# Stage change of a two-layer graph network on eight cores: another order of the last group's work, a weight split at another place, and the next stage's adjacency loaded and masked first

## The chip, the cores and the metric

One Trainium2 chip, all eight cores, each with 16 of the 128 graphs. A core has TensorE (PE), VectorE (DVE), ScalarE (ACT), GpSimd (POOL) and SyncE (SP, which here issues the loads and stores). The time is device microseconds of the slowest core. Before the change the median of three runs is 351.63 us (351.63 to 351.95).

## The reference

Each graph has 128 nodes with 384 features. Two attention layers follow each other, both on `h = relu(layernorm(x))`, both added to x:

```python
# layer 0, twice (l = 0, 1)
u = u_left * adj_tri + u_left * diag_mask + u_right * swapaxes(adj_tri, 1, 2)   # u_* = h @ (h W_*).T / sqrt(H)
delta = exp(u) * adj
ctx = (delta / sum(delta)) @ (h W_lin + b_lin)
h = relu(layer_norm(ctx) * a + b)
# layer 1
p = softmax(h @ h.T / sqrt(H));  delta = p * adjacency;  attn = delta / sum(delta)
ctx = attn_left @ h_left + diag * h_self + attn_right @ h_right
o = relu((ctx - mu) / sqrt(var + eps) * gamma + beta)
```

## The kernel before

A core works its 16 graphs in 4 groups of 4 (`G = 4`). All matrix products are made of three: each fp32 operand is split into a high part in fp32r (an ACT cast) and a low part (the difference, on DVE or POOL), and `split_product` adds high x high, high x low and low x high. There are two phases, `l0_phase` (both layers of the first network, A and B) and `l1_phase` (the second network), one block of instructions each; between them all engines meet.

In `l0_phase` the list `order` (lines 160 to 185) sets PE's order by hand: for each group `turn` (12 transposes of the normalised input into three banks), `project` (six products into `pt`), `values`, `scores`, `context`. The order in which ACT, DVE and POOL serve it is written out by hand too, and an engine does its instructions strictly in that order. The last steps belong to group LAST of layer B, beside `("turn", A, groups)`, which already turns the first group of the second network: its parts land in `ht_split`. `weights_high(n)` (ACT, line 510) and `weights_low(n)` (DVE, line 681) split the n-th weight; 6, 7 and 8 are the second network's. `last_scores` masks and sums two graphs' scores on DVE, `last_exponential` is ACT's, `last_mask_exp` DVE's, `last_e_high` ACT's, `last_e_low` DVE's. `turned` (ACT, line 446) and `turned_low` (DVE, line 624) make the two parts of a chunk. `last_values_low` (DVE, line 704) makes the low part of the fourth value, the other three are POOL's (line 906). PE's last two contexts need the second `last_e_low`, its last one also `last_values_low`.

In `l1_phase`, iteration 0 has work left over from the first network: `before_c`, the last but one group of layer B, is normalised by ACT (line 1317, "centring"), multiplied by a and moved by b on POOL (`before_times_a`, line 1626, `before_plus_b`, line 1633), and added to x on DVE (line 1483, "residual on xres"). The semaphore `before_step` counts these: 2 after POOL's bias, 3 after the centring of all four graphs, 4 and 5 after POOL's two steps, 6 after DVE's sum. The tail (`tail_c`, the last group of layer B) is scaled on ACT (line 1336) and follows later. POOL's masks (line 1701) make two triangles of the loaded adjacency, which DVE multiplies with the exponentials (`masked`, lines 1433 and 1434). POOL then makes the low parts of the left values (line 1694), the inverse of the next group's deviation (`front_inverse`, lines 1647, 1638, 1640, 1642), and the low parts of the right values. ACT's `centre(FRONT, ...)` (line 1306) needs this inverse, and PE's transposes (line 1272), which stand ahead of the contexts in PE's order, need the centred xin. The next group's scores (line 1235) need the low parts of the transposed chunks (DVE, line 1492). PE works through left, right and self values (lines 1223 to 1225) of four graphs each, then transposes and contexts.

Of the kernel before, what the change touches and what calls it, by code (L numbers as in the profile page):

```python
# [34 lines left out]
G = 4  # L35
A, B = 0, 1
# [15 lines left out]
def l0_phase(nc, kept, x, adj, adj_t, w_left, w_right, w_lin_t, b_lin, ln_cols, ln_a1, ln_b1, l1_consts, l1_weights, adj_diag, x2):  # L52
# [10 lines left out]
    with ExitStack() as ctx:  # L63
# [105 lines left out]
        for t in range(1, groups):  # L169
# [9 lines left out]
            else:  # L179
# [1 line left out]
                          ("values", B, t - 1, (0,)), ("scores", B, t - 1, ()), ("turn", B, t, ()),  # L181
                          ("values", B, t - 1, (1, 2, 3))]
        order += [("project", B, LAST, HALVES[0]), ("context", B, LAST - 1, ()), ("project", B, LAST, HALVES[1]),
                  ("values", B, LAST, (0,)), ("turn", A, groups, ()), ("scores", B, LAST, ()),
                  ("values", B, LAST, (1, 2, 3)), ("context", B, LAST, ())]


# [247 lines left out]

        @block.scalar
        def _(act):
            def turned(s, g):


                for k in range(KC):
                    bank, full, empty, use = bank_of("ht", s, g, k)

                    act.wait_ge(full, use)
                    affine = {} if s == A else {"scale": cols[:, 0, k:k + 1], "bias": cols[:, 1, k:k + 1]}
                    hi = act.activation(ht_hi[set_of(s, g)][:, k, :], bank[:], ACT.Relu, **affine)
                    if s == A:
                        hi.then_inc(ht_hi_ready, 1)
                    else:
                        act.activation(ht[set_of(s, g)][:, k, :], bank[:], ACT.Relu, **affine).then_inc(empty, 1)  # L450
# [9 lines left out]
            def val_high(s, g, graphs):  # L460
                for i in graphs:
                    _, _, empty, use = bank_of("val", s, g, i)

                    act.wait_ge(empty, use)
                    act.copy(val_hi[:, i, 0:H], val[:, i, :]).then_inc(val_hi_ready[s], 1)  # L465
# [11 lines left out]
            def last_exponential(half):  # L477

                two = slice(2 * half, 2 * half + 2)

                act.wait_ge(scores_summed[B], LAST + half + 1)
                act.activation(eu[:, two], eu[:, two], ACT.Exp, scale=1.0 / TEMPER).then_inc(exp_ready[B], 1)

            def last_e_high(half):
                two = slice(2 * half, 2 * half + 2)

                act.wait_ge(e_ready[B], LAST + half + 1)
                act.copy(eu_hi[:, two], eu[:, two]).then_inc(e_hi_ready[B], 1)

            def context_out(s, g):  # L490
                if s == B and 1 <= g < LAST:

                    act.wait_ge(x2_ready, g)
                for i in range(G):
                    bank, full, empty, use = bank_of("ctx", s, g, i)

                    act.wait_ge(full, use)
                    act.copy(c[A if g == LAST else s][:, i, :], bank[:, 0:HV]).then_inc(empty, 1)
# [8 lines left out]
            def weights_high(n):  # L507

                act.wait_ge(*loaded_of(n))
                act.copy(weight_hi(n), staging[n]).then_inc(w_hi_ready, 1)  # L510
# [62 lines left out]
            for j in ALL:  # L573
                pt_high(B, LAST, (j,))
                if j in (0, 1):
                    weights_high(6 + j)
                elif j == KC - 1:
                    context_out(B, LAST - 1)
                elif j == KC:
                    context_scale(B, LAST - 1)  # L580
            weights_high(8)
            val_high(B, LAST, (0,))
            turned(A, groups)
            last_exponential(0)
            last_e_high(0)
            val_high(B, LAST, (1,))
            last_exponential(1)
            val_high(B, LAST, (2,))
            last_e_high(1)
            val_high(B, LAST, (3,))  # L590
            context_out(B, LAST)

        @block.vector
        def _(dve):
# [83 lines left out]
            def weights_low(n):  # L678

                dve.wait_ge(w_hi_ready, weights_done(n))  # L680
                dve.tensor_tensor(weight_lo(n), staging[n], weight_hi(n).bitcast(F32), ALU.subtract).then_inc(w_ready, 1)
# [156 lines left out]
            for j in ALL:  # L838
                pt_low(B, LAST, (j,))
                if j in (0, 1):  # L840
                    weights_low(6 + j)
                elif j == KC - 1:
                    inverse_sums(B, LAST - 1)
            values_out(B, LAST, (0,))
            moments(B, LAST - 1, c[B], c_scaled[B])
            weights_low(8)
            last_scores(0)
            turned_low(A, groups, (0,))
            last_mask_exp(0)
            turned_low(A, groups, (1,))  # L850
            last_e_low(0)
            values_out(B, LAST, (1,))
            last_scores(1)
            values_out(B, LAST, (2,))
            last_mask_exp(1)
            values_out(B, LAST, (3,))
            last_e_low(1)
            last_values_low()
            turned_low(A, groups, (2,))

        @block.gpsimd
        def _(pool):
# [123 lines left out]
def l1_phase(nc, kept, x, x2, adj_t, out):  # L986
# [11 lines left out]
    with ExitStack() as ctx:  # L998
# [158 lines left out]
        @block.sync  # L1157
        def _(sp):
            def iteration(t):
                if t < groups - 2:  # L1160
                    if t >= 1:

                        wait_front(sp, t - 1)
                    sp.dma_start(xin[:], x_g[t + 1]).then_inc(x_loaded, 16)
                if t == 0:
                    sp.dma_start(adj_tr[:], adj_t_g[0]).then_inc(adj_loaded, 16)
                if t < groups - 1:

                    sp.wait_ge(masks_ready, t + 1)
                    sp.dma_start(adj_tr[:], adj_t_g[t + 1]).then_inc(adj_loaded, 16)  # L1170
                if t == 0:

                    sp.wait_ge(before_step, 6)
                    sp.dma_start(x_g[groups - 2], tail_x[:]).then_inc(x2_stored, 16)

                    sp.wait_ge(x2_stored, 16 * (groups - 1))
                    sp.dma_start(tail_x[:], l0_x_g[groups - 1]).then_inc(tail_loaded, 16)
                if t == groups - 1:

                    wait_front(sp, t - 1)  # L1180
                    sp.dma_start(xin[:], x_g[t - 1]).then_inc(x_loaded, 16)
                if t >= 2:

                    sp.wait_ge(out_ready, t - 1)
                    sp.dma_start(out_g[t - 2], xres[:]).then_inc(out_stored, 16)

                    sp.wait_ge(out_stored, 16 * (t - 1))
                if 1 <= t < groups - 1:
                    sp.dma_start(xres[:], x_g[t - 1]).then_inc(xres_loaded, 16)

            for t in range(groups):
                iteration(t)

            sp.wait_ge(out_ready, groups - 1)
            sp.dma_start(out_g[groups - 2][:, 0:G - 1], xin[:, 0:G - 1, :]).then_inc(out_stored, 16)
            for i in range(G - 2):

                sp.wait_ge(last_ready, i + 1)
                sp.dma_start(out[(groups - 1) * G + i], tail_x[:, i, :]).then_inc(last_stored, 16)

            sp.wait_ge(last_ready, G - 1)
            sp.dma_start(out[(groups - 1) * G - 1], xin[:, G - 1, :]).then_inc(last_stored, 16)

            sp.wait_ge(last_final, 1)
            sp.dma_start(out[n_graphs - 2], tail_x[:, G - 2, :]).then_inc(last_stored, 16)

            sp.wait_ge(out_stored, 16 * (groups - 1))
            sp.wait_ge(last_stored, 16 * G)
# [86 lines left out]
        def _(act):  # L1295
# [6 lines left out]
            def centre(n, g, src, z_buf):  # L1302

                act.wait_ge(inv_ready[n], g + 1)
                for i in range(G):
                    z = act.activation(z_buf[:, i, 0:H], src[:, i, 0:H], ACT.Identity, scale=inv[n][:, 3, i:i + 1],  # L1306
                                       bias=inv[n][:, 2, i:i + 1])
                    if i == G - 1 or (n == END and g == groups - 2):
                        z.then_inc(z_ready[n], 1)

            def iteration(t):
                table = jobs(t)
                if t == 0:

                    act.wait_ge(before_step, 2)
                    for i in range(G):
                        z = act.activation(before_c[:, i, 0:H], before_c[:, i, 0:H], ACT.Identity,
                                           scale=before_inv[:, 3, i:i + 1], bias=before_inv[:, 2, i:i + 1])
                    z.then_inc(before_step, 1)
                for half in range(2):  # L1320
                    bank, full, _, use = bank_of(("u", half), table)

# [7 lines left out]
                    ex = act.activation(e[:, i, :], e[:, i, :], ACT.Exp, scale=SCALE, accum_out=z_sum[:, t % 2, i:i + 1])  # L1330
                ex.then_inc(e_ready, 1)
                if t == 0:

                    act.wait_ge(tail_rsum_step, 2)
                    for i in range(G):
                        divided = act.activation(tail_c[:, i, 0:H], tail_c[:, i, 0:H], ACT.Copy, scale=tail_rsum[:, 1, i:i + 1])
                    divided.then_inc(tail_divided, 1)
# [277 lines left out]
        def _(pool):  # L1615
# [157 lines left out]
                before_add()  # L1773

            before_bias()
            before_times_a()

            pool.wait_ge(consts_set, 1)
            masks(0)
            before_plus_b()  # L1780
            for t in range(groups - 1):
                iteration(t)
# [81 lines left out]
```

## Time and profile before

| | us |
|---|---|
| median of 3 runs | 351.63 |
| the profiled execution | 351.5 |
| its span on the slowest core (2) | 349.8 |
| spans of the eight cores | 348.6 to 349.8 |
| PE busy | 328.8 (94%) |
| DVE busy | 268.5 (77%) |
| POOL busy | 215.4 (62%) |
| ACT busy | 168.9 (48%) |

The granted TensorE clock is 0.986 to 0.990 of full speed on all cores, as a mean. A span runs from a core's first to its last instruction. In the timelines an instruction's idle time is in brackets, with what ended it; rows that follow each other on one engine and line are merged (x4), and starts overlap the end of the instruction before, so that an operation's cost in a row of many is the row's length over its count.

### The profile page before, as it was taken

To read this page: it belongs to the slowest core of one execution; us is meant where nothing else is said; L and a number is where in the kernel's file an instruction comes from. 1 tells how busy PE (TensorE), PEld (TensorE's weight loads), DVE (VectorE), ACT (ScalarE), POOL (GpSimd) and SP (SyncE) were. 2 spreads that over 40 slices of the span, in tenths; PEclk is the share of its full clock that TensorE was granted. 3 is DMA by queue.
4 is the path that set the end of the run, shared out by engine and by line. 5 is a ranking of instruction groups with operands and counts; after the bars stand their busy time and mean duration, and the time that the engine had idled before them with its cause. 6 is when DMAs were issued, how large, how long until landed. Compare 5 with 4: busy or idle time off the path is not lost. (4 is left out here: it accounts for less than half of the span.)

```text
span 349.8 us, 5271 instructions; the slowest of 8 cores (348.6 to 349.8 us)
## 1 busy us (share of the span) xinstructions
PE 328.8 (94%) x1893; PEld 303.4 (87%) x1893; DVE 268.5 (77%) x572; ACT 168.9 (48%) x329; POOL 215.4 (62%) x252
## 2 busy tenths in 40 slices
PE   7999999999999999999999999899999999998860
PEld 7789889889889889889888989799989999997860
DVE  4778766657457667847778777939999889999997
ACT  2636464545348344448462595575407606717120
POOL 4025662503820993805976524459958998998984
PEclk9999999999999999999999999999999999999995
DMA  7982360100640000077000561041273000260213
GB/s 170 269 244 56 106 196 3 52 8 3 145 120 1 0 2 0 34 190 203 34 1 2 150 188 40 0 122 30 91 185 118 25 7 1 93 180 0 92 67 113
DMA packets 26570, 29.19 MB, mean 83 GB/s; under 512 B 1328, under 2 KB 26288, under 8 KB 26544
## 3 DMA queue, kind: packets, MB, share of 16 engines
q1 hardware_dynamic: 26400, 28.65, 28.7%
q8 instruction: 15, 0.25, 0.3%
q10 hardware_dynamic: 144, 0.20, 0.2%
q14 instruction: 11, 0.09, 0.1%
HBM read 23.34 MB, written 5.51 MB: 82 GB/s over the span
## 5 line engine op out<-in xcount | busy, mean ns | idle before, releaser
L636 DVE TENSOR_TENSOR pt_lo<-pp,pt_hi 128x512 fp32r<-128x512 f32 x48 | 32.6, 685 | 30.2 <-ACT pt_hi L458 30.2
L906 POOL TENSOR_TENSOR val_lo<-val,val_hi 128x384 fp32r<-128x384 f32 x31 | 30.2, 981 | 37.3 <-ACT val_hi L465 36.7
L458 ACT CAST pt_hi<-pp 128x512 fp32r<-128x512 f32 x48 | 28.1, 586 | 51.7 <-PE pp L354 51.7
L1223 PE MATMUL l_pq<-kept_w_hi,ht_split 128*128 128x384 f32 x144 | 49.3, 342 | 0.7 <-DVE l_val L1393 0.6
L1225 PE MATMUL l_pq<-kept_w_hi,ht_split 128*128 128x384 f32 x144 | 48.4, 336 | 0.0
L1224 PE MATMUL l_pq<-kept_w_lo,ht_split 128*128 128x384 f32 x144 | 48.4, 336 | 0.0
L1694 POOL TENSOR_TENSOR l_val_lo<-l_val,l_val_hi 128x384 fp32r<-128x384 f32 x32 | 32.6, 1044 | 2.6 <-ACT l_val_hi L1300 2.6
L465 ACT CAST val_hi<-val 128x384 fp32r<-128x384 f32 x32 | 16.1, 513 | 32.7 <-DVE val L649 32.5
L1223 PEld LDWEIGHTS l_pq<-kept_w_hi,ht_split 128*128 128x128 f32 x144 | 27.1, 188 | 2.0 <-DVE l_val L1393 2.0
L1224 PEld LDWEIGHTS l_pq<-kept_w_lo,ht_split 128*128 128x128 f32 x144 | 27.1, 188 | 0.0
L1225 PEld LDWEIGHTS l_pq<-kept_w_hi,ht_split 128*128 128x128 f32 x144 | 27.1, 188 | 0.0
L879 POOL TENSOR_TENSOR m_right<-adj_n,after 128x512 f32<-128x512 f32 x8 | 11.3, 1407 | 23.5 <-DMA adj_n<-in_adj 23.5
L914 POOL TENSOR_TENSOR eu<-um 128x512 f32<-128x512 f32 x7 | 10.0, 1432 | 24.7 <-DVE um L661 24.7
L649 DVE TENSOR_TENSOR val<-pq,bias 128x384 f32<-128x384 f32 x32 | 16.9, 550 | 6.7 <-PE pq L354 6.7
L352 PE MATMUL pp<-ht_hi_a,kept_w_hi 128*128 128x512 f32 x54 | 21.3, 394 | 0.0
L354 PE MATMUL pp<-ht_hi_a,kept_w_lo 128*128 128x512 f32 x54 | 21.3, 394 | 0.0
L353 PE MATMUL pp<-ht_lo_a,kept_w_hi 128*128 128x512 f32 x54 | 21.3, 394 | 0.0
L353 PE MATMUL pp<-ht_split,w_hi 128*128 128x512 f32 x54 | 21.1, 390 | 0.0
L354 PE MATMUL pp<-ht_split,w_lo 128*128 128x512 f32 x54 | 21.1, 390 | 0.0
L1300 ACT CAST l_val_hi<-l_val 128x384 fp32r<-128x384 f32 x32 | 14.8, 510 | 12.9 <-DVE l_val L1393 12.9
L352 PE MATMUL pp<-ht_split,w_hi 128*128 128x512 f32 x54 | 21.0, 389 | 0.0
L1393 DVE TENSOR_TENSOR l_val<-l_pq,l_bias 128x384 f32<-128x384 f32 x32 | 16.3, 544 | 2.9 <-PE l_pq L1225 2.9
(232 smaller groups left out, 1055.2 us busy)
## 6 DMA issues: line engine op xcount, KB each, us to landing
xres<-in_x SPq DMA_DIRECT2D x4, 768.0 KB, 6.2
xin<-x_scratch SPq DMA_DIRECT2D x4, 768.0 KB, 7.0
xin<-in_x SPq DMA_DIRECT2D x3, 768.0 KB, 9.0
x_scratch<-xres SPq DMA_DIRECT2D x3, 768.0 KB, 4.0
adj_tr<-in_adj_t SPq DMA_DIRECT2D x8, 256.0 KB, 5.4
adj_n<-in_adj SPq DMA_DIRECT2D x8, 256.0 KB, 7.0
l_xres<-x_scratch SPq DMA_DIRECT2D x2, 768.0 KB, 7.9
out<-l_xres SPq DMA_DIRECT2D x2, 768.0 KB, 4.4
```

The source lines that it names most:

```text
L352: pe.matmul(out, l_hi, r_hi, start=(n == 0), stop=False)
L353: pe.matmul(out, l_hi, r_lo, start=False, stop=False)
L354: mm = pe.matmul(out, l_lo, r_hi, start=False, stop=(n == last))
L458: act.copy(pt_hi[:, m, w, :], bank[:]).then_inc(pt_hi_ready[s], 1)
L636: dve.tensor_tensor(pt_lo[:, m, w, :], bank[:], pt_hi[:, m, w, :].bitcast(F32), ALU.subtract).then_inc(empty, 1)
L649: dve.tensor_tensor(val[:, i, :], bank[:, 0:H], bias[:, s, :], ALU.add).then_inc(empty, 1)
L906: pool.tensor_tensor(val_lo[:, i, 0:H], val[:, i, :], val_hi[:, i, 0:H].bitcast(F32), ALU.subtract).then_inc(val_lo_ready[s], 1)
L1223: pe.matmul(out_ap, l_hi, r_hi, start=(n == 0), stop=False)
L1224: pe.matmul(out_ap, l_hi, r_lo, start=False, stop=False)
L1225: mm = pe.matmul(out_ap, l_lo, r_hi, start=False, stop=(n == last))
L1393: dve.tensor_tensor(out_buf[:, i, 0:H], bank[:, 0:H], bias[:, w, :], ALU.add).then_inc(empty, 1)
L1694: pool.tensor_tensor(val_lo[w][:, i, 0:H], val[w][:, i, :], val_hi[w][:, i, 0:H].bitcast(F32), ALU.subtract).then_inc(val_lo_ready, 1)
```

## The change

- PE's order at the end of the first phase: values of graph 0, scores, turn (before: values, turn, scores).
- The split of the ninth weight (n = 8) moves from behind the last projections to the third (ACT) and fourth (DVE) of them.
- ACT and DVE do both halves' scores, exponentials and masks one after the other, and the turned chunks alternate with the rest.
- Second phase: SP issues the adjacency's load ahead of xin's; POOL makes the masks ahead of `before_times_a`; ACT centres two graphs of `before_c` before and two behind the exponentials.

```diff
-                  ("values", B, LAST, (0,)), ("turn", A, groups, ()), ("scores", B, LAST, ()),
+                  ("values", B, LAST, (0,)), ("scores", B, LAST, ()), ("turn", A, groups, ()),
...
         @block.scalar
-            def turned(s, g):
-                for k in range(KC):
+            def turned(s, g, chunks=range(KC)):
+                for k in chunks:
...
                 elif j == KC - 1:
                     context_out(B, LAST - 1)
+                    weights_high(8)
                 elif j == KC:
                     context_scale(B, LAST - 1)
-            weights_high(8)
             val_high(B, LAST, (0,))
-            turned(A, groups)
             last_exponential(0)
+            last_exponential(1)
             last_e_high(0)
-            val_high(B, LAST, (1,))
-            last_exponential(1)
-            val_high(B, LAST, (2,))
+            turned(A, groups, (0,))
             last_e_high(1)
-            val_high(B, LAST, (3,))
+            turned(A, groups, (1, 2))
+            val_high(B, LAST, (1, 2, 3))
             context_out(B, LAST)
...
         @block.vector
                 elif j == KC - 1:
                     inverse_sums(B, LAST - 1)
+                elif j == KC:
+                    weights_low(8)
             values_out(B, LAST, (0,))
             moments(B, LAST - 1, c[B], c_scaled[B])
-            weights_low(8)
             last_scores(0)
+            last_scores(1)
+            last_mask_exp(0)
+            last_mask_exp(1)
+            last_e_low(0)
+            last_e_low(1)
             turned_low(A, groups, (0,))
-            last_mask_exp(0)
+            values_out(B, LAST, (1,))
             turned_low(A, groups, (1,))
-            last_e_low(0)
-            values_out(B, LAST, (1,))
-            last_scores(1)
             values_out(B, LAST, (2,))
-            last_mask_exp(1)
+            turned_low(A, groups, (2,))
             values_out(B, LAST, (3,))
-            last_e_low(1)
             last_values_low()
-            turned_low(A, groups, (2,))
...
         @block.sync      (second phase)
+                if t == 0:
+                    sp.dma_start(adj_tr[:], adj_t_g[0]).then_inc(adj_loaded, 16)
                 if t < groups - 2:
                     if t >= 1:
                         wait_front(sp, t - 1)
                     sp.dma_start(xin[:], x_g[t + 1]).then_inc(x_loaded, 16)
-                if t == 0:
-                    sp.dma_start(adj_tr[:], adj_t_g[0]).then_inc(adj_loaded, 16)
...
         @block.scalar    (second phase)
+            def before_centre(graphs):
+                for i in graphs:
+                    z = act.activation(before_c[:, i, 0:H], before_c[:, i, 0:H], ACT.Identity,
+                                       scale=before_inv[:, 3, i:i + 1], bias=before_inv[:, 2, i:i + 1])
+                return z
...
                     act.wait_ge(before_step, 2)
-                    for i in range(G):
-                        z = act.activation(...)
-                    z.then_inc(before_step, 1)
+                    before_centre((0, 1))
...
                 ex.then_inc(e_ready, 1)
                 if t == 0:
+                    before_centre((2, 3)).then_inc(before_step, 1)
                     act.wait_ge(tail_rsum_step, 2)
...
         @block.gpsimd    (second phase)
             before_bias()
-            before_times_a()
             pool.wait_ge(consts_set, 1)
             masks(0)
+            before_times_a()
             before_plus_b()
```

## Rows read from the trace of the kernel before

**Rows 1.** The page: its head and one row of its costliest groups.

```profile
span 349.8 us, 5271 instructions; the slowest of 8 cores (348.6 to 349.8 us)
...
L465 ACT CAST val_hi<-val 128x384 fp32r<-128x384 f32 x32 | 16.1, 513 | 32.7 <-DVE val L649 32.5
```

**Rows 2.** Chain of waits at the second phase's start: start, length, what.

```profile
228.13 6.75 DMA l_adj_tr<-in_adj_t
...
235.01 1.24 POOL l_m_lr L1701 x2
236.34 1.43 DVE l_et L1433
```

**Rows 3.** Timeline of PE: start, length, instruction, idle before it.

```profile
212.88 1.47 PE L343 MATMUL pp<-ident,xin 128*128 128x128 f32 x12
214.11 0.36 PE L352 MATMUL pq<-pt_hi,ht_hi_a 128*128 128x256 f32 x1
...
225.60 0.45 PE L352 MATMUL pq<-val_hi,eu_hi 128*128 128x386 f32 x1 [1.17 <-DVE eu_lo L726]
...
227.75 1.67 PE L1235 MATMUL l_pp<-ht_split 128*128 128x256 f32 x12 [0.83 <-PEq L63]
...
249.73 1.53 PE L1272 MATMUL l_pp<-ident,xin 128*128 128x128 f32 x12 [0.43 <-ACT xin L1306]
...
256.33 1.67 PE L1235 MATMUL l_pp<-ht_split 128*128 128x256 f32 x12 [0.59 <-DVE ht_split L1492]
```

**Rows 4.** Stretches: busy us of PE, PEld, DVE, ACT, POOL; clock, DMA share, GB/s.

```profile
256.30:282.80 26.50, 26.47 (x163) 26.43 (x164) 23.72 (x58) 12.98 (x30) 21.64 (x31) 1.00 0.33 100
```

**Rows 5.** Timeline of ACT.

```profile
228.25 2.51 ACT L1317 ACTIVATE c<-c,inv_b 128x384 f32<-128x384 f32 x4 [0.81 <-POOL inv_b L1620]
...
233.85 2.12 ACT L1336 ACTIVATE c<-c,l_tail_rsum 128x384 f32<-128x384 f32 x4
...
247.17 2.51 ACT L1306 ACTIVATE xin<-xin,l_inv 128x384 f32<-128x384 f32 x4 [2.49 <-POOL l_inv L1642]
```

**Rows 6.** Timeline of POOL.

```profile
219.64 1.02 POOL L906 TENSOR_TENSOR val_lo<-val,val_hi 128x384 fp32r<-128x384 f32 x1
...
230.84 3.63 POOL L1626 TENSOR_TENSOR c<-c,a 128x384 f32<-128x384 f32 x4 [2.62 <-ACT c L1317]
...
236.20 4.54 POOL L1633 TENSOR_TENSOR c<-c,b 128x384 f32<-128x384 f32 x4
240.69 3.64 POOL L1694 TENSOR_TENSOR l_val_lo<-l_val,l_val_hi 128x384 fp32r<-128x384 f32 x4
244.29 1.19 POOL L1647 TENSOR_TENSOR l_inv<-l_mv,num 128x4 f32<-128x4 f32 x1
```

**Rows 7.** Timeline of DVE.

```profile
215.81 1.33 DVE L681 TENSOR_TENSOR kept_w_lo<-ht_a,kept_w_hi 128x1152 fp32r<-128x1152 f32 x1
...
218.19 0.68 DVE L624 SCALAR_TENSOR_TENSOR ht_split<-pp,ht_split 128x512 fp32r<-128x512 f32 x1
...
242.21 1.92 DVE L1393 TENSOR_TENSOR l_val<-l_pq,l_bias 128x384 f32<-128x384 f32 x4
244.05 1.37 DVE L1447 TENSOR_TENSOR l_et_lo<-l_et,l_et_hi 128x1024 fp32r<-128x1024 f32 x1
...
247.67 2.05 DVE L1483 SCALAR_TENSOR_TENSOR xres<-c,xres 128x1536 f32<-128x1536 f32 x1
...
265.05 0.69 DVE L1433 TENSOR_TENSOR l_et<-l_e,l_m_lr 128x512 f32<-128x512 f32 x1 [0.29 <-ACT l_e L1330]
```

**Rows 8.** DMA view, 236 to 240 us: issue, size, us to landing.

```profile
l_adj_tr<-in_adj_t SPq DMA_DIRECT2D x1, 256.0 KB, 2.4
```

**Rows 9.** Stretches at the trace's start and end, columns as in rows 4.

```profile
2.00:2.50 0.50, 0.50 (x4) 0.50 (x3) 0.00 (x0) 0.08 (x1) 0.06 (x1) 1.00 0.78 200
...
5.00:5.50 0.50, 0.50 (x7) 0.50 (x6) 0.24 (x2) 0.00 (x0) 0.44 (x1) 1.00 1.11 141
...
342.50:343.00 0.50, 0.00 (x0) 0.00 (x0) 0.50 (x2) 0.00 (x0) 0.47 (x1) 0.50 0.23 80
```

More of the change, by code:

```diff
@@ L1315, in iteration @@
                     act.wait_ge(before_step, 2)
-                    for i in range(G):
-                        z = act.activation(before_c[:, i, 0:H], before_c[:, i, 0:H], ACT.Identity,
-                                           scale=before_inv[:, 3, i:i + 1], bias=before_inv[:, 2, i:i + 1])
-                    z.then_inc(before_step, 1)
+                    before_centre((0, 1))
                 for half in range(2):
```

## The prediction

> **What bounds the kernel now.** I took the profiled execution: span 349.8 us, reported time 351.5 us, so 1.7 us lie around the span [rows 1]; the median of the runs shown is 351.63 us, 0.1 us above it. The page gives PE 94% of the span, so a microsecond in which PE stands still is nearly always a microsecond of the end. I then read the chain of waits around the stage change. It enters the second stage through the load of the adjacency (issued 228.13, 6.75 us), POOL's masks (235.01 to 236.25) and DVE's two masked products (first start 236.34) [rows 2], and from there stays on DVE until PE starts the next group's scores at 256.33, which waited 0.59 us for DVE's last low part [rows 3]. From there PE is busy 26.47 of the next 26.50 us [rows 4]. So whatever moves the start at 256.33 moves the end.
>
> The chain follows only the latest releaser. PE's timeline shows a second line that ends almost as late: the transposes at 249.73 waited 0.43 us for ACT's centring of xin [rows 3], which started at 247.17 when POOL's inverse came [rows 5]. POOL was busy without a pause from 230.84 to there: times a (230.84, 3.63 us), masks, plus b (236.20, 4.54), four value lows (240.69, 3.64), the inverse from 244.29 [rows 6]. POOL's queue is in program order, so what is late at its head is late at its end. This second line, not the chain's, is what I think decides.
>
> **Part 1, the end of the first stage.** The PE order scores, turn, values costs PE nothing: the twelve transposes (212.88) and the 36 score matmuls (214.11) change places [rows 3]. Scores need the last projection's low part; the turn covered that wait, and DVE is done with it just before PE needs it, so I take nothing, at most 0.1. The scores' start moves by 1.23 us, 214.11 to 212.9, their second half is complete at about 217.5 (4.4 us of matmuls and the pipe). The ninth weight's split (DVE 1.33 us at 215.81 [rows 7], ACT about as long) moves among the projections, where both engines wait for PE between two banks; PE needs each bank only three projections later. I take nothing for it, bounds 0 and +0.3.
>
> DVE then works off: second half masked and summed 1.2 (217.5 to 218.7), exponential 0.5 on ACT, mask 0.4 (219.6). The two low parts of e meet POOL's value low at 219.64, 1.02 us long [rows 6], and end near 221.2. Three chunk lows at 0.6 (one row: 0.68 with its latency) and three values at 0.48 (1.92 for four) [rows 7] follow in the new alternation, 3.25 us: 224.45. ACT's cast of the fourth value takes 0.5 [rows 1], DVE's last value low, as wide as a value, 0.6 with the semaphore: 225.6. The fourth context, three matmuls and the pipe, 0.8: 226.4. Before, PE's last two contexts started when the second e low came (225.60, after 1.17 us idle) and took six matmuls and the pipe, 1.3, to 226.9 [rows 3]. Gain 0.5 us. Bounds: 0 (the new order puts the fourth value's low as late as the old) and 1.2 (the whole idle of 1.17 goes). The barrier follows the last context's copy, so the second stage starts 0.5 earlier. **Term: -0.5.** Below I keep the old clock, with the stage's first instructions at 227.7.
>
> **Part 2, the adjacency first.** The same load, alone on the queue, landed 2.4 us after issue later in the trace [rows 8]. Issued at 227.7 it lands near 230.2, at the latest with the old 6.75 us at 234.5. Masks take 1.24: ready at 231.5. xin lands near 235, and is first read after DVE's fourth left value at about 236.9, so its later place in the queue costs nothing; SP's other loads wait for much later events. The masked products now wait for ACT's exponentials alone. These end where ACT's next work starts, 233.85 [rows 5]. So the products start at 234.0 instead of 236.34, and without POOL's plus b beside them they take 0.69 each (as at 265.05) and not 1.43 [rows 2, 7]. DVE is 3.7 us earlier at that point, but is then held by PE's right values: the fourth is copied out by 243.1, against 244.1 before (242.21 + 1.92 [rows 7]). On DVE's line that leaves 1.0 us, of which PE can use the 0.59 it waited.
>
> **Part 3, ACT's centring of before_c in two halves, and POOL.** Before, ACT centred four graphs from 228.25, 2.51 us, and POOL's times a began when it was done [rows 5, 6]. Now two come first, 1.26 us, which lets ACT copy the cross scores earlier. But DVE's sums start only after the first left value (231.0), which stays, so the exponentials still end at 233.85. The other two graphs follow them: 233.85 + 1.26 = 235.11. The semaphore that times a waits for is given only there, for all four. Times a starts at 235.2, not 230.84: 4.35 us late. What was in between, the masks and a wait, is already done (1.77 us), and plus b loses its meeting with the masked products (4.54 - 3.63 = 0.9). Step by step: 235.2 + 3.63 + 3.63 + 3.64 = 246.1 for the end of the four value lows, against 244.29 [rows 6]. That is the least: +1.8 us.
>
> Two meetings with DVE come on top. DVE's low part of the masked exponentials (1.37 us at 244.05, then beside POOL's small operation [rows 7]) is now due at 243.1, inside the value lows. The nearest row for such a meeting is plus b against two masked products: POOL lost 0.9 us. I take 1.0: 247.1. DVE's residual on xres (2.05 us at 247.67 [rows 7]) follows the tail moments and is due at 246.8, so it falls on the inverse instead of the right values. The inverse took 2.9 us before (244.29 to 247.17), 1.0 of which was its first operation standing 1.19 us beside DVE [rows 6]: 1.9 bare. For the residual I take 1.4 of its 2.05, as it was timed beside POOL's work and some of it may fall behind the inverse: 247.1 + 1.9 + 1.4 = 250.4, 3.2 us later than 247.17. Bounds for both meetings together: 0 and 3.4 (1.37 + 2.05, both operations in full), I take 2.4.
>
> The Trainium skill, "SBUF — State Buffer", section "Who interferes with whom", says that a VectorE operation with two SBUF inputs and a GpSimd one exclude each other for the whole instruction. By that rule the first meeting costs POOL about 1.1 and not 0.9, and the sum would be 0.1 to 0.2 higher. The rows at 236 agree in kind: both engines stretch there.
>
> **Where it lands.** ACT centres xin in 2.51 us [rows 5], so PE's transposes start at 250.4 + 2.55 = 252.95 instead of 249.73. From there transposes and contexts took 6.0 us until PE was dry (256.33 - 0.59 - 249.73 [rows 3]); started without a wait, the scores need not see the pipe's 0.2. So they start at 252.95 + 5.8 = 258.75 instead of 256.33; DVE's lows, due near 256, no longer decide. The shift is +2.4. Bounds, from those of the meetings: 0 and +3.4. **Term: +2.4.** Nothing later gives it back: until 282.8 PE has no wait, and the third and fourth groups hang on PE's last contexts.
>
> **PE's clock.** PE was dry at 249.30 (249.73 - 0.43 [rows 3]); now it is from there, or a little earlier, until 252.95, some 4 us. At the end of the trace, where PE has nothing left to do, the granted clock falls to 0.50, that is 1.2 instead of 2.4 GHz [rows 9]. So it may fall in this gap too. The price of coming back, by the nearest rows: at the very start 4 transposes pass in half a microsecond, by 5.0 us 7 do [rows 9], though the clock is shown as 1.00 in both; from the first transpose to the quick pace some 1.3 us are lost. Bounds 0 and 5.5 (all transposes and contexts at half speed). I take half of 1.3, since PE may come just through. **Term: +0.6.** The Trainium skill, "TensorE: Matmul & The Clock Gate", section "Part 1: The HAM clock gate", says that an idle PE is put at half clock and needs sustained work to get back. By it the whole 1.3 would be due, 354.7 us (half of the forecast's chance, and inside its own range); the rows of the end agree with the fall, none here shows it inside a gap of 4 us.
>
> **Sum.** 351.5 - 0.5 + 2.4 + 0.6 = 354.0 us, 0.7% above before.
>
> **Rivals.** (a) DVE's line decides, as the chain says, and POOL's delay is hidden: PE saves its 0.59 wait and 0.2 of small waits on top of the 0.5: 350.2. For it: the chain of waits names no POOL arithmetic behind the masks. Against: PE waited 0.43 us for POOL's line already, and (a) holds only if the inverse comes by about 247.2, while the queue's least is 246.1 + 1.9 = 248.0. Chance 0.15, for an error in my reading of where ACT's second half falls.
> (b) The first stage gains its full 1.2 and the meetings fall apart, the late centring costing 0 to 1.5: 350.3 to 351.8, say 351.2. For it: which engine goes first decides each meeting. Chance 0.18.
> (c) The clock falls on the slowest core and stays down over transposes and contexts: 5.5 in place of 0.6, 358.9. Chance 0.05. It decides where the clock is down when the transposes start and PE's work after them doesn't bring it back.
> (d) The change does not do what it says, because the load first in the queue is no faster (6.75 us): masks at 235.7; then plus and times a are late all the same. The time is that of the forecast, since POOL waits for masks before times a, +0.5. It is in the forecast's share.
>
> **How the numbers follow.** The forecast has 0.62, its own range 352.3 to 356 (the shift from +1.5 to +3.4, the clock 0 to 1.3, the first stage -1.0 to 0). I put 0.2% (0.7 us) as what can be told from no change. Slower: forecast 0.62 and (c) 0.05, 0.67. Same: most of (b), 0.17. Faster: (a) and the rest of (b), 0.16. The range 350.9 to 356.0 leaves out (a) and (c).
>
> **What would show it.** Right: times a starts 7.5 us after the stage's first instruction (3.1 before), ACT's centring of xin 22.7 us after it (19.4 before), an idle of 3 to 4.5 us before the transposes named for ACT's xin; masked products at 0.69 us starting 6.3 after (8.6 before). First stage: no idle of 1.17 for the e low, but a wait before the fourth context. Wrong: transposes without a wait, or the scores still released by DVE's lows; then (a). A clock below 1.0 in the stretch of the contexts shows the clock term.

## The result and the profile after

The changed kernel takes 356.77 us (median of four runs, 356.52 to 356.98), the kernel before 351.79 us beside it: 5.0 us more, a ratio of 1.0139 with a 95% interval of 1.0126 to 1.0151. The prediction had the sign and most of the mechanism; its 354.0 us is 2.8 us too low, and the time lies 0.8 us above its range.

The head of the page, its clock line in 40 slices, and its chain of waits by engine:

```profile
span 355.1 us, 5271 instructions; the slowest of 8 cores (353.3 to 355.1 us)
...
PEclk9999999999999999999999999999789999999996
...
PE 14%; DVE 10%; POOL 6%; ACT 3%; issue 2%; DVEq 0%; POOLq 0%
```

Before, DVE led that chain with 15% and the load of the adjacency stood in it. Now there is no load in it and POOL has 6% instead of 2%. The clock line has a dent in the middle that it didn't have before.

The chain itself, from the exponentials of the second stage's first iteration to PE's transposes (start, length, what):

```profile
233.72 0.70 ACT l_e L1333 x4
234.41 1.21 ACT c L1313 x2
235.70 3.66 POOL c L1630 x4
239.42 3.63 POOL c L1637 x4
243.06 4.58 POOL l_val_lo L1698 x4
247.63 1.69 POOL l_inv L1651
...
251.09 2.51 ACT xin L1306 x4
253.65 2.82 PE l_pp L1272 x12
```

This is the line that the prediction put in place of the chain's: ACT's second half of the centring, times a, plus b, the value lows, the inverse, the centring of xin. The timeline of PE in the same stretch:

```profile
228.28 1.67 PE L1235 MATMUL l_pp<-ht_split 128*128 128x256 f32 x12 [0.83 <-PEq L63]
...
253.65 2.82 PE L1272 MATMUL l_pp<-ident,xin 128*128 128x128 f32 x12 [4.53 <-ACT xin L1306]
...
262.06 1.60 PE L1235 MATMUL l_pp<-ht_split 128*128 128x256 f32 x12
```

All these rows are of core 2, the slowest in both profiles. Counted from the stage's first score matmul, the transposes come at 25.37 us, before at 21.98 [rows 3]: 3.4 us later. The next scores come at 33.8 us, before at 28.6: 5.2 us later. So 1.8 us more are lost behind the transposes, although a wait of 0.59 us for DVE has gone. The stretches show why (columns as in rows 4):

```profile
250.00:251.00 1.00, 0.00 (x0) 0.00 (x0) 1.00 (x6) 0.00 (x0) 0.84 (x3) 1.00 0.82 301
...
252.00:253.00 1.00, 0.00 (x0) 0.00 (x0) 1.00 (x5) 1.00 (x3) 1.00 (x3) 0.95 0.33 115
253.00:254.00 1.00, 0.35 (x2) 0.36 (x3) 0.50 (x3) 0.59 (x1) 1.00 (x2) 0.50 0.00 0
...
258.00:259.00 1.00, 1.00 (x5) 1.00 (x4) 0.46 (x1) 0.00 (x0) 0.52 (x1) 0.50 0.06 9
259.00:260.00 1.00, 1.00 (x6) 1.00 (x5) 0.16 (x1) 0.00 (x0) 0.00 (x0) 0.64 0.82 126
260.00:261.00 1.00, 1.00 (x7) 1.00 (x6) 0.62 (x1) 0.00 (x0) 0.00 (x0) 1.00 1.10 364
```

PE stands still, near the end of the gap the granted clock falls from 1.00 to 0.50 (2.4 to 1.2 GHz), and it is back only at about 259.7, six microseconds of PE's work later. The twelve transposes take 2.82 us instead of 1.53. On all eight cores they take 2.40 to 2.82 us, where before they took 1.53 on each. The clock comes back at different times, at 256.8 on core 1 and at 259.8 on core 2, so that transposes and contexts together take from 7.0 us (cores 1 and 7) to 8.4 (core 2).

POOL's own rows, and then DVE's, show the two meetings at the sizes they were given:

```profile
239.42 3.63 POOL L1637 TENSOR_TENSOR c<-c,b 128x384 f32<-128x384 f32 x4
243.01 4.62 POOL L1698 TENSOR_TENSOR l_val_lo<-l_val,l_val_hi 128x384 fp32r<-128x384 f32 x4
247.59 1.72 POOL L1651 TENSOR_TENSOR l_inv<-l_mv,num 128x4 f32<-128x4 f32 x1
249.39 1.02 POOL L1642 TENSOR_TENSOR l_inv<-l_inv,num 128x4 f32<-128x4 f32 x1
...
243.39 1.72 DVE L1451 TENSOR_TENSOR l_et_lo<-l_et,l_et_hi 128x1024 fp32r<-128x1024 f32 x1
...
247.36 1.89 DVE L1487 SCALAR_TENSOR_TENSOR xres<-c,xres 128x1536 f32<-128x1536 f32 x1
```

Plus b runs undisturbed at 3.63 (4.54 before [rows 6]); the value lows take 4.62 instead of 3.64, as DVE's low part (243.39) falls among them; and the first step of the inverse, four columns wide, takes 1.72 beside DVE's residual (247.36).

### The profile page after: what moved, and what is told of

Same layout as the page of the kernel before. It is cut to its first block and busy times, and to the rows that moved or that the text cites. A ratio compares the mean times of both kernels' runs of the same rounds, so it can differ in the third digit from the quotient of the medians.

```text
span 355.1 us, 5271 instructions; the slowest of 8 cores (353.3 to 355.1 us)
## 1 busy us (share of the span) xinstructions
PE 331.9 (93%) x1893; PEld 307.8 (87%) x1893; DVE 266.3 (75%) x572; ACT 168.9 (48%) x329; POOL 214.5 (60%) x252
## 5 line engine op out<-in xcount | busy, mean ns | idle before, releaser
L458 ACT CAST pt_hi<-pp 128x512 fp32r<-128x512 f32 x48 | 28.3, 589 | 51.1 <-PE pp L354 51.1
L879 POOL TENSOR_TENSOR m_right<-adj_n,after 128x512 f32<-128x512 f32 x8 | 12.1, 1513 | 24.2 <-DMA adj_n<-in_adj 24.2
```

The lines of the kernel that those rows point to most:

```text
L458: act.copy(pt_hi[:, m, w, :], bank[:]).then_inc(pt_hi_ready[s], 1)
```

## The experiments

**Theories.** P: PE waits for POOL's queue, which starts late because ACT gives the semaphore for times a behind the exponentials. C: on top of that the low clock after the gap costs PE about 2.6 us. Rival Q: the new order of the loads, or the first stage, does the harm.

**1. The centring whole again.** The changed kernel, with one part undone:

```diff
-                    before_centre((0, 1))
+                    for i in range(G):
+                        z = act.activation(before_c[:, i, 0:H], before_c[:, i, 0:H], ACT.Identity,
+                                           scale=before_inv[:, 3, i:i + 1], bias=before_inv[:, 2, i:i + 1])
+                    z.then_inc(before_step, 1)
...
-                    before_centre((2, 3)).then_inc(before_step, 1)
```

> The changed kernel with one part undone: ACT centres all four graphs of before_c ahead of the exponentials again, and gives the semaphore there. Theory P (POOL's queue starts late because ACT gives it the semaphore late): times a starts about 4.1 us after the stage's first instruction (7.4 in the changed kernel, 3.1 before), the wait of PE ahead of the transposes shrinks from 4.5 us to under 1.5, the clock stays at 1.00, and the time is 351.3 to 352.6. Rival Q (the first stage's order or the loads' order does the harm, POOL's start doesn't matter): the time stays at 356 or more.

Measured: 355.09 us as the median, but from 351.54 to 355.76 over nine runs; ratio 1.0061 (1.0032 to 1.0090). Neither theory had that. The cores differ: in the profiled run their spans are 348.2, 350.7, 353.8, 348.5, 350.0, 350.4, 349.7 and 351.6 us. POOL's timelines of two cores, first core 0, whose stage began at 227.18:

```profile
229.93 1.22 POOL L1701 TENSOR_SCALAR_AFFINE_SELECT l_m_lr<-l_adj_tr 128x512 f32<-128x512 f32 x2 [2.28 <-DMA l_adj_tr<-in_adj_t]
231.11 4.09 POOL L1626 TENSOR_TENSOR c<-c,a 128x384 f32<-128x384 f32 x4
235.28 3.98 POOL L1633 TENSOR_TENSOR c<-c,b 128x384 f32<-128x384 f32 x4
239.21 3.65 POOL L1694 TENSOR_TENSOR l_val_lo<-l_val,l_val_hi 128x384 fp32r<-128x384 f32 x4
```

and core 2 (228.22), with its transposes on PE:

```profile
233.56 1.22 POOL L1701 TENSOR_SCALAR_AFFINE_SELECT l_m_lr<-l_adj_tr 128x512 f32<-128x512 f32 x2 [4.88 <-DMA l_adj_tr<-in_adj_t]
234.75 4.56 POOL L1626 TENSOR_TENSOR c<-c,a 128x384 f32<-128x384 f32 x4
239.39 3.64 POOL L1633 TENSOR_TENSOR c<-c,b 128x384 f32<-128x384 f32 x4
242.99 4.61 POOL L1694 TENSOR_TENSOR l_val_lo<-l_val,l_val_hi 128x384 fp32r<-128x384 f32 x4
...
253.61 2.30 PE L1272 MATMUL l_pp<-ident,xin 128*128 128x128 f32 x12 [4.19 <-ACT xin L1306]
```

With the masks at the head of POOL's queue the whole queue waits for the load, and the load, though first on its queue, lands anywhere from 2.7 to 5.3 us after the stage's start. Where times a starts within 4.3 us of the stage's start (cores 0, 3, 6) PE waits 0.2 us or nothing for the transposes, and the span is 348.2 to 349.7. From 4.45 us on (cores 4, 7, 5, 1, 2) it waits 2.1 to 4.2 us. There is a step between 4.26 us (core 6: a wait of 0.20) and 4.45 us (core 4: 2.11): 0.2 us more at the head become 1.9 at the transposes, since the value lows now meet DVE's low part (4.68 against 3.63), and the inverse meets the residual in its last step (1.69 against 0.20), where on core 6 only its first step is long (1.19 against 0.20). That step agrees with P's meetings. And a second way to a late POOL was found, which I had only as a range: the landing.

**2. The first stage alone.** The kernel before with the parts of the change in `l0_phase` (PE's order, `weights_high(8)` and `weights_low(8)` among the projections, the new orders of ACT and DVE).

> The kernel before with only the first stage's part of the change (order scores, turn, values; ninth weight's split; the orders of ACT and DVE). Reading of the changed kernel's trace: the fourth context starts no earlier, since POOL's low parts of the values come later; 0.0 to 0.3 us slower than before, 351.7 to 352.1. Rival (the prediction's term): 0.5 us faster, 351.2 to 351.4.

Measured: 352.01 us, ratio 1.0001 (0.9993 to 1.0010). No gain and no loss; the term of -0.5 is wrong. PE's contexts in it:

```profile
224.94 0.41 PE L352 MATMUL pq<-val_hi,eu_hi 128*128 128x386 f32 x1 [0.29 <-issue]
...
226.14 0.41 PE L352 MATMUL pq<-val_hi,eu_hi 128*128 128x386 f32 x1 [0.43 <-issue]
```

The one idle of 1.17 us for the second low part of e is gone, and smaller ones stand there instead. The profile names no engine for them, but each ends 0.1 us after one of POOL's low parts of the values (at 224.84 and 226.04).

**3. The adjacency first alone.** The kernel before, with SP's two loads exchanged and POOL's masks ahead of times a.

> The kernel before with only the adjacency loaded first by SP and masked first by POOL. Theory P: POOL's times a starts about 1 us later than before, which its later meetings with DVE decide; DVE's line is earlier; 351.0 to 352.3. Rival (the chain of waits was right): DVE's line decides, and PE gets its 0.6 us: 350.8 to 351.2. Under Q (the loads' order does the harm): 354 or more.

Measured: 355.24 us, ratio 1.0081 (1.0061 to 1.0102). The spans run from 348.8 to 353.8 us: P's explanation holds on the cores whose PE starts the stage at full pace, but its time was too low, since it took the landing at 2.4 us. On cores 2, 4 and 5 the stage's first scores take 2.8 to 2.9 us instead of 1.67 (experiment 6 shows the same), so PE itself comes later and has no wait, on core 4 with times a at 4.94 us. Core 6, with times a 3.90 us after the stage's start, has no wait at the transposes; core 7, with 6.35, waits:

```profile
253.61 2.40 PE L1272 MATMUL l_pp<-ident,xin 128*128 128x128 f32 x12 [4.02 <-ACT xin L1306]
260.82 1.60 PE L1235 MATMUL l_pp<-ht_split 128*128 128x256 f32 x12
```

So Q is half right: the masks' new place alone makes the kernel slower. It does so by P's path, as experiments 5, 6 and 8 show.

**4. PE kept busy in the gap.** The changed kernel with

```diff
             def transposes(t, table):
+                if t == 0:
+                    warm_bank = bank_of(("ht", 0), table)[0]
+                    for _ in range(36):
+                        pe.transpose(warm_bank[:, 0:P], ident[:], ident[:])
```

> The changed kernel with 36 more transposes of the identity on PE just ahead of its wait for the centred xin in the first iteration (they write a bank that the real transposes then overwrite; about 4.0 us of work in a gap of 4.5). Theory C (the low clock after the gap costs PE 2.6 us): the clock stays at 1.00, transposes and contexts take 5.9 instead of 8.4 us, and the time is 353.8 to 354.6. Rival (the low clock is hidden, since PE's contexts wait for value lows anyway): no change, 356.4 to 357.

Measured: 354.45 us, ratio 1.0067 (1.0054 to 1.0080), 2.3 us less than the changed kernel (2.5 when each is set against the kernel before that ran beside it, 351.79 and 351.96), for 36 useless transposes. C holds, with 2.3 instead of 2.6. The granted clock stays at 1.00 on all eight cores. PE's timeline:

```profile
253.96 1.53 PE L1276 MATMUL l_pp<-ident,xin 128*128 128x128 f32 x12 [0.60 <-ACT xin L1310]
259.56 1.59 PE L1235 MATMUL l_pp<-ht_split 128*128 128x256 f32 x12
```

The transposes come as late as in the changed kernel (25.36 us after the stage's start), but at 1.53 us, and the next scores follow 5.6 us after their start, on every core, instead of 7.0 to 8.4. So the low clock cost 1.4 us on one core and 2.8 on another. What is left against the kernel before, 2.5 us, is P's share.

**5. The inverse ahead of the left value lows.** The changed kernel, on POOL in the first iteration:

```diff
             def iteration(t):
+                if t == 0:
+                    front_inverse(t)
                 for i in range(G):
                     value_low(LEFT, i, t)
-                front_inverse(t)
+                if t > 0:
+                    front_inverse(t)
```

> The changed kernel with one move on POOL: in the second stage's first iteration the inverse for xin's centring comes ahead of the four left value lows, not behind them. Times a still starts 7.4 us after the stage's first instruction. Theory P (PE waited for POOL's queue ahead of the inverse, and that is all): the inverse ends 4 to 5 us earlier, PE waits under 0.5 us for the transposes, the clock stays at 1.00, and the time is 350.9 to 352.3; contexts may wait a little for the right value lows. Rival (the late centring of before_c hurts in another way, by the value lows that the contexts need): the wait moves to the contexts and the time is 354 or more.

Measured: 351.81 us, ratio 1.0004 (0.9996 to 1.0013), all cores within 0.6 us. Five microseconds are gone by moving four small operations. POOL starts times a as late as before, but xin's centring no longer stands behind its value lows:

```profile
235.85 3.65 POOL L1630 TENSOR_TENSOR c<-c,a 128x384 f32<-128x384 f32 x4 [3.17 <-ACT c L1313]
239.59 3.62 POOL L1637 TENSOR_TENSOR c<-c,b 128x384 f32<-128x384 f32 x4
243.17 0.20 POOL L1651 TENSOR_TENSOR l_inv<-l_mv,num 128x4 f32<-128x4 f32 x1
```

PE's transposes have no wait (20.7 us after the stage's start). The next scores come at 28.2 us, and again wait 0.61 us for DVE's low part. Before they came at 28.6 on core 2, whose load landed last, but at 28.0 to 28.3 on the other seven, so the early masked products leave PE 0.4 us on that core and next to nothing elsewhere. A context waits 0.68 us on the way; the profile names no engine for it, and that it is for the value lows, now behind the inverse, is likely but not shown.

**6. The same on the adjacency-first kernel** (experiment 3 with the inverse ahead).

> The kernel before with the adjacency loaded and masked first, and the inverse ahead of the left value lows. If the cores on which the load lands late are slow only because POOL's queue stands behind it ahead of the inverse, all cores now agree within 1 us, and the time is 350.8 to 351.5. Rival (a late landing costs PE whatever POOL's order is): single cores still 2 to 5 us longer, 353 to 355.

Measured: 352.38 us, ratio 1.0014 (1.0004 to 1.0024). Of the 3.3 us that experiment 3 lost (355.24 against 351.96 beside it) all but half a microsecond is back. The expected 350.8 to 351.5 was missed, and the cores agree within 2.0 us, not 1 (348.9 to 350.9). On core 7, the slowest, there is no wait at the transposes, but the stage's first twelve score matmuls show 2.82 us instead of 1.67:

```profile
226.00 0.44 PE L352 MATMUL pq<-val_hi,eu_hi 128*128 128x386 f32 x1 [1.18 <-DVE eu_lo L726]
228.16 2.82 PE L1235 MATMUL l_pp<-ht_split 128*128 128x256 f32 x12 [0.83 <-PEq L63]
250.36 1.47 PE L1272 MATMUL l_pp<-ident,xin 128*128 128x128 f32 x12
```

So PE runs slowly there right after the two short waits at the stage change, 1.18 and 0.83 us: the granted clock falls to 0.50 at 228.3 and is back at 231.7. Core 1 shows the same, and so do three cores in experiment 3 and one in experiment 7. Why it does so on some cores and not on others stays open; in the kernel before, with the same two waits, no core shows it in its profiled run.

**7. The split centring alone.** The kernel before with only ACT's centring in two halves.

> The kernel before with only ACT's centring of before_c split, two graphs behind the exponentials. Theory P: times a starts 7.4 us after the stage's first instruction, the masks stand behind it, PE waits 4 us or more ahead of the transposes, the clock falls, 356.5 to 359. Rival (only the loads' new order does harm): 351.5 to 352.5.

Measured: 357.05 us, ratio 1.0147 (1.0132 to 1.0162). The size was expected, the place was not. The masks stand behind times a here, so the masked products start at 240.86, DVE copies values out late, and PE runs out of banks for values:

```profile
240.86 1.41 DVE L1437 TENSOR_TENSOR l_et<-l_e,l_m_lr 128x512 f32<-128x512 f32 x1 [6.46 <-POOL l_m_lr L1705]
...
244.06 0.69 PE L1223 MATMUL l_pq<-kept_w_hi,ht_split 128*128 128x384 f32 x1 [4.04 <-DVE l_val L1397]
```

There is no wait ahead of the transposes. The clock falls here too, to 0.50 from 243.4 to 250.3 on this core. In these two kernels a POOL queue that starts 4.3 us late costs about the same, though a different product of it is the first to be missed.

**8. The loads exchanged alone.** The kernel before with only SP's exchange; POOL keeps times a ahead of the masks.

> The kernel before with only SP's two loads exchanged; POOL keeps times a ahead of the masks. By P a late landing of up to 6 us after the stage's start is hidden behind times a: no core waits long, and the masks start up to 0.5 us earlier. 351.3 to 352.0, all cores alike. Rival (the load itself, first on the queue, disturbs the cores): single cores 2 to 5 us longer as with the masks first.

Measured: 351.56 us, ratio 0.9993 (0.9984 to 1.0002), all cores within 1.1 us. The load's new place alone does no harm. Its landing is hidden behind times a:

```profile
231.54 3.63 POOL L1626 TENSOR_TENSOR c<-c,a 128x384 f32<-128x384 f32 x4 [2.62 <-ACT c L1317]
235.11 1.24 POOL L1701 TENSOR_SCALAR_AFFINE_SELECT l_m_lr<-l_adj_tr 128x512 f32<-128x512 f32 x2
```

**9 and 10. A version that beats both.** Number 10 is the first stage's part and SP's exchange together; number 9 adds on DVE, behind the second low part of e:

```diff
-            turned_low(A, groups, (0,))
-            values_out(B, LAST, (1,))
-            turned_low(A, groups, (1,))
-            values_out(B, LAST, (2,))
-            turned_low(A, groups, (2,))
-            values_out(B, LAST, (3,))
+            values_out(B, LAST, (1, 2))
+            turned_low(A, groups, (0, 1))
+            values_out(B, LAST, (3,))
+            turned_low(A, groups, (2,))
             last_values_low()
```

> The changed kernel's first stage and its earlier adjacency load, with POOL's and ACT's second-stage orders as before; on DVE, values 1 and 2 are copied out ahead of the chunks' low parts, and value 3 ahead of the last one. Reading: in the changed first stage PE's last three contexts wait for value lows, which start late because DVE copies the values out behind the chunks' low parts. If so, the waits before the contexts mostly go, the stage ends 0.3 to 0.6 us earlier, and the time is 351.0 to 351.4. Rival (the lows of e and the cast on ACT are what is late): no change against e10, 351.5 to 352.0.

> The changed kernel's first stage and its earlier adjacency load, with POOL's and ACT's second-stage orders as before, nothing else. Neither part alone moved the time by more than 0.1%, so 351.4 to 352.0.

Measured: number 10 351.64 us, ratio 0.9994 (0.9985 to 1.0003); number 9 351.03 us, ratio 0.9977 (0.9967 to 0.9987). Number 9 is 0.9 us faster than the kernel before and 5.7 us faster than the changed one. POOL's and DVE's rows of number 10 and then of number 9:

```profile
224.20 0.87 POOL L906 TENSOR_TENSOR val_lo<-val,val_hi 128x384 fp32r<-128x384 f32 x1 [3.67 <-ACT val_hi L465]
225.26 1.02 POOL L906 TENSOR_TENSOR val_lo<-val,val_hi 128x384 fp32r<-128x384 f32 x1 [0.19 <-ACT val_hi L465]
...
226.38 0.56 DVE L703 TENSOR_TENSOR val_lo<-val,val_hi 128x384 fp32r<-128x384 f32 x1 [0.68 <-POOL val_lo L906]
```

```profile
223.66 1.84 POOL L904 TENSOR_TENSOR val_lo<-val,val_hi 128x384 fp32r<-128x384 f32 x2 [3.07 <-ACT val_hi L465]
...
225.73 0.56 DVE L703 TENSOR_TENSOR val_lo<-val,val_hi 128x384 fp32r<-128x384 f32 x1
```

The two profiles are level before this place (POOL's first value low starts at 219.34 and at 219.39). In number 9 the third value's low part is ready at 225.5 instead of 226.3, DVE's last one starts 0.65 us earlier without a wait, and none of PE's contexts waits any more. So the new first stage is worth about 0.6 us (number 10 against number 9), but only when DVE copies the values out before the chunks' low parts, which nobody waits for before the stage change.

## Why the prediction was wrong, by its own steps

**The line that decides: right.** Times a starts 7.4 us after the stage's first instruction (7.5 predicted), the masked products 6.2 us after it at 0.69 us each (6.3), ACT's centring of xin 22.8 us after it (22.7), and PE's wait of 4.53 us is named for it (3 to 4.5). The value lows lost 1.0 us to DVE and the inverse 1.5 (1.0 and 1.4). The term was +2.4; what is left when the clock is kept up is 2.5 us (experiment 4). Rival (a), the chain of waits' own line, is refuted: it had the time fall to 350.2, and even with POOL's delay out of PE's way DVE's earlier masked products leave PE 0.4 us on one core and the time at 351.81 (experiment 5).

**The clock: the step that failed.** The mechanism was named, and the case was given +0.6 us, half of 1.3. It measures 2.3 us (experiment 4 against the changed kernel). Two things were mis-sized. The 1.3 came from the first transposes of the kernel [rows 9], which were slow for some 3 us; here, on core 2, the clock had fallen just before the work began (252.9), and the work from 253.65 to 259.7, 6 us, ran at half of it. And the half for a core that may come just through was a mean, where the slowest of eight cores counts: all eight fell, and the one that came back last was the slowest. The rule of the Trainium skill in "TensorE: Matmul & The Clock Gate", section "Part 1: The HAM clock gate", that an idle PE is put at half clock and needs sustained work to get back, is borne out by the stretches above; the 354.7 us that I drew from it took the same 1.3 and were too low too.

**The first stage: -0.5 predicted, 0 measured** (experiment 2). Two steps of that sum failed. The first value's low part on POOL began at 219.00 in the changed kernel, 0.6 us earlier than the 219.64 of before [rows 6]: with the weight's split gone from DVE, the first of POOL's small steps took 0.20 us instead of 1.22. So it met DVE's masks and not its low parts, and those two masks took 1.58 us:

```profile
219.00 1.19 POOL L906 TENSOR_TENSOR val_lo<-val,val_hi 128x384 fp32r<-128x384 f32 x1
...
219.23 1.58 DVE L719 TENSOR_TENSOR eu<-eu,adj_tr 128x256 f32<-128x256 f32 x2
...
226.02 0.56 DVE L703 TENSOR_TENSOR val_lo<-val,val_hi 128x384 fp32r<-128x384 f32 x1 [0.67 <-POOL val_lo L906]
```

And the sum waited for DVE's queue alone, at values and chunks, and had DVE's last low part start as soon as ACT's cast was done. It also waits for POOL's low part of the third value (0.67 us, 226.02), which that order makes late. Experiment 9 removes this wait together with those of the contexts, and gets 0.6 us for it.

**The landing of the load: 2.4 us assumed, 2.5 to 5.3 found.** In the changed kernel (2.6 to 3.6) it cost nothing, because times a waited for ACT anyway until 7.4 us. It doesn't enter the result, but alone it would have made the change slower (experiment 3), which the prediction did not see; its rival (d) had the load late and the time hardly moved.

**The sum.** Measured: 0 for the first stage, +2.5 for the late transposes, +2.3 for the clock, 4.8 of the 5.0; the 0.2 left is no more than what the kernel before differs between the two comparisons (351.79 and 351.96). The prediction had -0.5, +2.4, +0.6. The upper end of the range, 356.0, took the clock at no more than 1.3.

## What to carry to other kernels

Where an engine's queue is in program order, look at what its first instruction waits for and follow the queue to every consumer: the chain of waits shows only the releaser that came last, and here the other one had only 0.59 us to spare, the wait of the next scores for DVE, and making it late cost 5 us. Don't put an instruction that waits for a load at the head of a queue that others depend on, if another one can go first; the load's landing differs from core to core, and the slowest core is the time. A gap on TensorE can cost more than its length: add the work at half clock behind it, and take that for the slowest core, not as a mean.

## What the runs showed of the hardware

The price of the low clock, 2.3 us for a gap of 4.5, was larger than I expected, since PE's work behind the gap, on core 2 from 253.65 to 259.7, ran at 0.50 of the clock. It differs from core to core, 1.4 to 2.8 us for the same gap. Shorter gaps can bring it too: in experiment 1 core 7 has its transposes at 2.82 us after a wait of 2.23, while core 1 has them at 1.53 after 2.77; and experiment 6 shows it behind waits of 1.18 and 0.83.

A 256 KB load that is first on its queue, with a 768 KB one right behind it, lets the masks start 2.7 to 5.3 us after the stage's start, different on each of eight cores in one run (experiment 1); alone, such a load took 2.4 us from its issue [rows 8].

Operations of VectorE with two inputs in SBUF and GpSimd's operations hold each other up even where one of them is tiny: four columns on POOL took 0.20 us alone (experiment 5) and 1.72 us beside DVE's residual (the changed kernel).
